# Products of the first group of a chunk made on GpSimd, with w replicated by DMA

### What is the reference?

```
xz = layernorm(x) @ in_proj_w ; u, z = split(xz)          # Din = 256
u  = silu(causal_conv4(u) + conv_b)
dt, B, C = split(u @ x_proj_w)                            # N = 16 states
delta = softplus(dt @ dt_proj_w + dt_proj_b)
h_t = exp(delta_t * A) * h_(t-1) + (delta_t * u_t) * B_t  # for each of 256 x 16 states
y_t = sum over n of h_t * C_t  + D * u_t
x  = x + residual + (y * silu(z)) @ out_proj_w
x  = x + (one of 8 experts per row, F = 512, blended with the row)
```

### What does the change do?

In chunks 1 to 7 the four products of group 0 are no longer made by VectorE. When w of the chunk is there, SyncE starts four DMAs that copy w of the first 32 channels to the four quarters of the partitions (`w_rep`, in the tile e). GpSimd multiplies that by the four B tiles in one instruction of 128x2048 (`mul_group`), in its order ahead of the carry copy of group 6 of the chunk before. The result lies in SBUF, in the tiles ln and relu of the softplus, and the four scans read it there and not in PSUM. TensorE's `spread_w` of group 0 is left out for these chunks. Since ln and relu hold the products until the first four scans are done, ScalarE makes them for the next chunk after tile 11 of da, where it was after tile 8.

```diff
--- before.py
+++ after.py
@@ -35,6 +35,8 @@
     K = G * J
     DA_RING, H_RING = 8, 16
     UZ = 3
+    DVE_MULS = K - J
+    SPREADS = G - 1
     PAD = TAPS - 1
     EARLY = 2 * CB
     assert DM == P and N == S * J and K % H_RING == 0 and 2 * N + R <= P
@@ -84,9 +86,11 @@
 
         xh = sb("xh", [P, CB, P])
         xn_t = sb("xn_t", [P, B * (PAD + L)])
-        ln = sb("ln", [P, HALVES, C])
-        relu = sb("relu", [P, HALVES, C])
+        ln_relu = sb("ln_relu", [P, 2, HALVES, C])
+        ln, relu = ln_relu[:, 0, :, :], ln_relu[:, 1, :, :]
+        dbu_pool = ln_relu[:, :, :, :].rearrange("p a h t -> p (a h) t")
         e = sb("e", [P, HALVES, C])
+        w_rep = e[:, 0, :]
         u = sb("u", [P, UZ, HALVES, C])
         zg = sb("zg", [P, UZ, HALVES, C])
         w = sb("w", [P, 2, HALVES, C])
@@ -165,6 +169,8 @@
         wrep_ready = sem("wrep_ready")
         exp_done = sem("exp_done")
         mul_done = sem("mul_done")
+        pool_mul_done = sem("pool_mul_done")
+        w_rep_landed = sem("w_rep_landed")
         scan_done = sem("scan_done")
         carry_saved = sem("carry_saved")
         hc_done = sem("hc_done")
@@ -214,6 +220,18 @@
         def xn_cols(f, shift):
             return at(f * C + (f // SEQ_CHUNKS) * PAD + shift, C)
 
+        def on_pool(f, k):
+
+            return k < J and not (isinstance(f, int) and f == 0)
+
+        def muls(f, k):
+
+            return DVE_MULS * f + k
+
+        def spreads(f, gr):
+
+            return SPREADS * f + gr
+
         def walk(eng, body):
 
 
@@ -244,12 +262,18 @@
                 sp.wait_ge(scr_written, 16 * n + 16)
                 if not isinstance(n, int) or n >= 2:
                     sp.wait_ge(consts_ready, 1)
-                    sp.wait_ge(mul_done, K * n - K)
+                    sp.wait_ge(mul_done, muls(n - 1, J))
                     sp.wait_ge(hc_done, K * n - K)
                 src = bc_scratch.rearrange("(j s) t -> s j t", s=S)
                 for st in range(S):
                     dst = bc_rep[DG * st:DG * st + DG, at(n % 2, 1), :, :].rearrange("p o j t -> p (o j) t")
                     sp.dma_start(dst, src[st:st + 1, :, :].broadcast_to([DG, 2 * J, C])).then_inc(bcrep_landed, 16)
+
+            def w_replicate(n):
+                sp.wait_ge(w_ready, n + 1)
+                for st in range(S):
+                    sp.dma_start(w_rep[DG * st:DG * st + DG, :],
+                                 w[0:DG, at(n % 2, 1), 0, :].rearrange("p o t -> p (o t)")).then_inc(w_rep_landed, 16)
 
             def delta_replicate(n):
                 sp.wait_ge(consts_ready, 1)
@@ -261,6 +285,8 @@
                     for st in range(S):
                         sp.dma_start(delta_rep[DG * st:DG * st + DG, gr, :],
                                      delta[DG * q:DG * q + DG, half, :]).then_inc(drep_landed[gr], 16)
+                    if gr == 1 and not (isinstance(n, int) and n == 0):
+                        w_replicate(n)
 
             bc_replicate(0)
             delta_replicate(0)
@@ -275,7 +301,8 @@
                     delta_replicate(f + 1)
             walk(sp, body)
 
-            sp.wait_ge(mul_done, K * (CHUNKS - 1))
+            sp.wait_ge(mul_done, muls(CHUNKS - 1, J))
+            sp.wait_ge(pool_mul_done, CHUNKS - 2)
             sp.wait_ge(hc_done, K * (CHUNKS - 1))
             sp.dma_start(w1_stage.rearrange("p e (c d) -> p e c d", c=FC),
                          W1.rearrange("e (c p) d -> p e c d", p=P)).then_inc(w1_in, 16)
@@ -341,14 +368,25 @@
                     g.tensor_tensor(d, d, relu[:, :, :], ALU.add).then_inc(delta_ready, 1)
                 else:
                     pool.wait_ge(delta_ready, n + 1)
-                    pool.wait_ge(wrep_ready, G * n - G)
+                    pool.wait_ge(wrep_ready, spreads(n - 1, 1))
                     g.tensor_tensor(w[:, at(n % 2, 1), :, :].rearrange("p o h t -> p (o h) t"), d,
                                     u[:, at(n % UZ, 1), :, :].rearrange("p o h t -> p (o h) t"), ALU.mult).then_inc(w_ready, 1)
+
+            def mul_group(n):
+
+                pool.wait_ge(w_rep_landed, 64 * n)
+                pool.wait_ge(bcrep_landed, 64 * n + 64)
+                pool.wait_ge(delta_ready, n + 1)
+                g.tensor_tensor(dbu_pool, w_rep.unsqueeze(1).broadcast_to([P, J, C]),
+                                bc_rep[:, at(n % 2, 1), 0:J, :].rearrange("p o j t -> p (o j) t"),
+                                ALU.mult).then_inc(pool_mul_done, 1)
 
             def body(f, first, second, finish):
                 for gr in range(G):
                     if 2 <= gr < 6 and second:
                         softplus_step(f + 1, gr - 2)
+                    if gr == 6 and second:
+                        mul_group(f + 1)
                     pool.wait_ge(scan_done, K * f + J * gr + J)
                     at0 = (J * gr) % H_RING
                     g.tensor_copy(carry[:, at(slot(f) + 1, 1), J * gr:J * gr + J].rearrange("p o k -> p (o k)"),
@@ -429,8 +467,8 @@
             def mul(f, k):
                 gr, j = divmod(k, J)
                 if j == 0:
-                    dve.wait_ge(wrep_ready, G * f + gr + 1)
-                if k == 0:
+                    dve.wait_ge(wrep_ready, spreads(f, gr) + 1)
+                if k == (0 if isinstance(f, int) and f == 0 else J):
                     dve.wait_ge(bcrep_landed, 64 * f + 64)
                 if not isinstance(f, int) or K * f + k >= 2:
                     dve.wait_ge(scan_done, K * f + k - 1)
@@ -441,12 +479,16 @@
             def scan(f, k):
                 gr, j = divmod(k, J)
                 dve.wait_ge(exp_done, K * f + k + 1)
-                dve.wait_ge(mul_done, K * f + k + 1)
+                if not on_pool(f, k):
+                    dve.wait_ge(mul_done, muls(f, k) + 1)
+                elif k == 0:
+                    dve.wait_ge(pool_mul_done, f)
                 if k % 8 == 0 and (not isinstance(f, int) or 4 * f + k // 8 >= 2):
                     dve.wait_ge(nsum_done, 4 * f + k // 8 - 1)
                 if j == 0 and (not isinstance(f, int) or f >= 1):
                     dve.wait_ge(carry_saved, K * f - K + J * gr + J)
-                v.tensor_tensor_scan(h[:, k % H_RING, :], da[:, k % DA_RING, :], dbu[k % 2][:, :],
+                v.tensor_tensor_scan(h[:, k % H_RING, :], da[:, k % DA_RING, :],
+                                     dbu_pool[:, k, :] if on_pool(f, k) else dbu[k % 2][:, :],
                                      carry[:, at(slot(f), 1), k], ALU.mult, ALU.add).then_inc(scan_done, 1)
 
             inner_variances(1, EARLY, BLOCKS)
@@ -479,8 +521,9 @@
                         gate(f - 1, 1)
                     if k == 26:
                         gate(f, 0)
-                    mul(f, k)
-                    mul(f, k + 1)
+                    if not on_pool(f, k):
+                        mul(f, k)
+                        mul(f, k + 1)
                     scan(f, k)
                     scan(f, k + 1)
             walk(dve, body)
@@ -561,6 +604,8 @@
             def softplus_parts(n):
                 for half in range(HALVES):
                     act.wait_ge(dmm_done, 2 * n + half + 1)
+                    if half == 0 and (not isinstance(n, int) or n >= 2):
+                        act.wait_ge(scan_done, K * n - K + J)
                     if half == 0 and (not isinstance(n, int) or n >= 1):
                         act.wait_ge(delta_ready, n)
                     a.activation(ln[:, half, :], pa[1 - half][:, :], ACT.Abs, bias=dt_bias[:, half:half + 1])
@@ -659,7 +704,7 @@
                         bc_out(f + 1)
                     if first and k == 6:
                         norm_out(f + 2)
-                    if second and k == 8:
+                    if second and k == 11:
                         softplus_parts(f + 1)
                     if second and k == 16:
                         softplus_logs(f + 1)
@@ -742,10 +787,10 @@
 
             def spread_w(f, gr):
                 half, q = divmod(gr, Q)
-                if gr == 0:
+                if gr == (0 if isinstance(f, int) and f == 0 else 1):
                     pe.wait_ge(w_ready, f + 1)
                 if not isinstance(f, int) or f >= 1 or gr >= 2:
-                    pe.wait_ge(mul_done, K * f + J * gr - J)
+                    pe.wait_ge(mul_done, muls(f, max(J * gr - J, J)))
                 t.matmul(w_ps[gr % 2][:, :], spread[:, q, :], w[:, at(f % 2, 1), half, :].rearrange("p o t -> p (o t)"),
                          start=True, stop=True).then_inc(wrep_ready, 1)
 
@@ -837,8 +882,6 @@
                 for gr in range(G):
                     if gr + 1 < G:
                         spread_w(f, gr + 1)
-                    elif second:
-                        spread_w(f + 1, 0)
                     if second and gr == 0:
                         project_bc_dt(f + 1)
                         if first:
```

### What did one profiled run look like?

One profiled execution on the slowest core, in us unless ns is written; L12 is line 12 of the kernel. 1 busy time (PEld: TensorE's weight loads), 2 busy tenths in 40 slices (PEclk: granted clock), 3 DMA queues, 4 the chain that ended last, 5 costly groups with the idle time before them and its releaser, 6 DMA issues. The chain is left out here.

```text
span 675.8 us, 8904 instructions
## 1 busy us (share of the span) xinstructions
PE 486.8 (72%) x1999; PEld 234.6 (35%) x1999; DVE 573.2 (85%) x976; ACT 384.9 (57%) x660; POOL 477.3 (71%) x282
## 2 busy tenths in 40 slices
PE   0896668877886986787698674777884614978883
PEld 0342212222331322233133221323441413977773
DVE  2469999999999999999999999999997592755553
ACT  1578955774785667577567656644551102656552
POOL 5504797698679769858967975996665444777774
PEclk9997879887987988799798786977897855999998
DMA  7074625404603531450362147147102497878760
GB/s 183 4 160 93 125 65 106 85 20 104 128 0 78 110 65 31 97 124 0 89 120 44 42 104 203 29 96 206 74 0 124 144 245 272 323 282 296 260 229 17
DMA packets 45965, 80.69 MB, mean 119 GB/s; under 512 B 9006, under 2 KB 18546, under 8 KB 45681
## 3 DMA queue, kind: packets, MB, share of 16 engines
q1 hardware_dynamic: 41408, 74.67, 41.0%
q0 software_dynamic: 2496, 4.76, 2.8%
q10 hardware_dynamic: 2032, 0.95, 0.7%
HBM read 31.46 MB, written 9.45 MB: 61 GB/s over the span
## 5 line engine op out<-in xcount | busy, mean ns | idle before, releaser
L449 DVE TENSOR_TENSOR_SCAN h<-da,carry,dbu 128x512 f32<-128x512 f32 x256 | 313.8, 1268 | 1.6 <-ACT da L608 1.6
L362 POOL TENSOR_TENSOR h<-h,bc_rep 128x2048 f32<-128x2048 f32 x64 | 289.9, 4529 | 12.6 <-POOL carry L354 12.6
L608 ACT ACTIVATE da<-delta_rep,a_rep 128x512 f32<-128x512 f32 x256 | 173.1, 716 | 98.2 <-DVE h L449 97.5
L437 DVE TENSOR_TENSOR dbu<-w_ps,bc_rep 128x512 f32<-128x512 f32 x256 | 163.5, 687 | 0.0
L767 PE MATMUL y_ps<-h,gather 128*32 128x512 f32 x512 | 137.8, 688 | 25.5 <-POOL h L362 25.5
L749 PE MATMUL w_ps<-w,spread 128*128 (+1 forms) x128 | 82.2, 728 | 71.4 <-DVE dbu L437 70.5
L767 PEld LDWEIGHTS y_ps<-h,gather 128*32 128x32 f32 x512 | 30.4, 125 | 138.7 <-issue 94.2
L354 POOL COPY carry<-h 128x4 f32 (+1 forms) x64 | 12.1, 189 | 83.0 <-DVE h L449 83.0
L712 PE MATMUL pa<-xn_t,w_tap 128*128 (+1 forms) x128 | 59.6, 612 | 1.6 <-ACT xn_t L531 1.0
L749 PEld LDWEIGHTS w_ps<-w,spread 128*128 128x128 f32 x128 | 22.8, 212 | 109.0 <-issue 69.5
L1103 POOL DMA_INDIRECT rows<-x_rows,id_in x39 | 38.2, 978 | 21.3 <-issue 10.7
(11 more groups left out here) (188 smaller groups left out, 614.5 us busy)
## 6 DMA issues: line engine op xcount, KB each, us to landing
now<-record SPq DMA_DIRECT2D x39, 579.0 KB, 3.8
bc_rep<-bc_scratch SPq DMA_DIRECT2D x32, 512.0 KB, 10.1
delta_rep<-delta SPq DMA_DIRECT2D x256, 64.0 KB, 2.0
record<-w_turned SPq DMA_DIRECT2D x2, 2048.0 KB, 11.0
x_rows<-x_ext SPq DMA_DIRECT2D x4, 532.0 KB, 8.5
x_ext<-in_L_attn_x SPq DMA_DIRECT2D x4, 512.0 KB, 9.8
xn_t<-in_L_ffn_W SPq DMA_DIRECT2D x1, 2048.0 KB, 9.5
w_turned<-xn_t SPq DMA_DIRECT2D x1, 2048.0 KB, 14.4
```

What stands on the lines that cost most here:

```text
L362: g.tensor_tensor(hk, hk, c_rep, ALU.mult).then_inc(hc_done, J)
L437: v.tensor_tensor(dbu[k % 2][:, :], w_ps[gr % 2][:, :], bc_rep[:, at(f % 2, 1), j, :].rearrange("p o t -> p (o t)"), ALU.mult).then_inc(mu ...
L449: v.tensor_tensor_scan(h[:, k % H_RING, :], da[:, k % DA_RING, :], dbu[k % 2][:, :], carry[:, at(slot(f), 1), k], ALU.mult, ALU.add).then_ ...
L608: a.activation(da[:, k % DA_RING, :], delta_rep[:, gr, :], ACT.Exp, scale=a_rep[:, gr, j:j + 1]).then_inc(exp_done, 1)
```

### How fast was the old version?

| | before |
|---|---|
| median of 3 runs | 676.22 us |
| profiled execution, its own time | 677.56 us |
| span of its profile | 675.8 us |
| VectorE busy | 573.2 us (85%) |
| TensorE busy | 486.8 us (72%) |
| GpSimd busy | 477.3 us (71%) |
| ScalarE busy | 384.9 us (57%) |

### What did the forecast say?

VectorE was taken to bound the chunks: 676.2 - 16.5 for products left out + 8 for new stalls = 667.7, put at 667 us, between 659.5 and 673. Chances: 0.88 faster by over 0.2%, 0.05 within 0.2%, 0.07 slower.

### Did it help?

The edit cost 5.1% of the run time.

The kernel after takes 711.22 us (median of 4 runs, 710.33 to 712.42) against 676.23 us before in the same series. The ratio is 1.051, with a 95% interval of 1.049 to 1.053: 5% slower, where 667 us had been forecast.

| | after | change |
|---|---|---|
| span | 708.6 us | +32.8 |
| VectorE busy | 606.4 us (86%) | +33.2 |
| GpSimd busy | 520.4 us (73%) | +43.1 |
| TensorE busy | 482.7 us (68%) | -4.1 |
| ScalarE busy | 386.7 us (55%) | +1.8 |

A forecast was written before the change was run, and what follows sets the result against it.

The forecast's parts named there:

- Leaving out 28 products saves 16.5 us on VectorE: VectorE, chunks 1 to 7: four products fewer in each, at about 0.59 us apiece, take off 16.5 us.
- Nothing is added if the scan takes as long with an SBUF operand: VectorE's scans of group 0: reading products in SBUF adds 0 us, provided a scan takes as long as before.
- GpSimd's product costs 4.53 us and is there in time: GpSimd, one added instruction a chunk: 4.53 us, ending at about 280.6, ahead of the chunk's start at 282.43.
- The bad case that the prediction named: Late w copies or growing GpSimd lag make scans wait 2.5 us more in seven chunks: about 685 us; slower had chance 0.07.
- The C products of groups 6 and 7 slip later: GpSimd behind its added product: group 7's C product ends near 290.3 instead of 287.6, against a chunk running 2.4 us earlier.
- The lateness of the sums costs about 8 us through the z projection and da, in chunks 1 to 5; chunks 6 and 7 keep their gain: TensorE's late sums delay z projection, ScalarE's zg and da: 1.5 to 2 us in each of chunks 1 to 5, 8 together.

### Why was the prediction wrong?

The main cause: moving the products from PSUM to SBUF gave the scans two SBUF inputs, and such a scan made almost no headway while GpSimd multiplied tiles of h by C, an instruction of 4.5 us that reads SBUF (a C product). In each of chunks 1 to 7 the four scans of the first group (group 0) met two C products. These 28 scans took 83.5 us in all, where four such scans with GpSimd held still took 4.79 us, which is 33.5 us for seven groups. That is 50 us lost. Against the 16.5 us of products no longer made by VectorE it leaves 33.5 us, and VectorE was busy 33.2 us longer and the span was 32.8 us longer. With nothing changed back but the place that the scans read (they then read old products, so the second term is not the reference's), the kernel took 670.7 us and not 711.2 (the kernel before took 679.5 beside it). These 40 us are about the 50 us of the collision less the 11 us that the scans then waited longer for other engines.

Point by point:

- *Leaving out 28 products saves 16.5 us on VectorE.* Right. The products' line fell from 163.5 to 145.3 us busy, 18.2 us of rows that overlap their neighbours a little. With the scans reading PSUM again, VectorE was busy 557.0 us against 573.2 before, which is 16.2 us less. The 0.59 us of a product came from a spacing of 3.54 us, which holds for the later pairs; the pair at 282.43 is 3.59 us ahead of its next.
- *Nothing is added if the scan takes as long with an SBUF operand.* This is the step that failed. It was set down as a condition and priced at nothing. The scan's length was right by itself (1.26 us with GpSimd held), but not beside GpSimd: 3.04 us on average, up to 5.46. The scans and products of the profile before could not show it, since all of them read one input in PSUM. It did show a C product that starts at 283.04 us, 0.6 us behind a chunk's first VectorE instruction, just where the new scans went. It also had one VectorE instruction in the experts' layer that looks much the same: 3.00 us beside a GpSimd instruction over the same tile, and ending 0.7 us behind it, where the VectorE instruction of the same width just ahead took 1.45 us. It has one SBUF tensor as input and not two, and no run tested it.

```profile
548.52 1.45 DVE L1211 TENSOR_TENSOR is_tile<-tile_of,tile_at 128x1248 f32<-128x1248 f32 x1
550.01 3.00 DVE L1215 TENSOR_SCALAR carried<-is_tile,part_of 128x1248 bf16<-128x1248 f32 x1
550.05 2.28 POOL L1094 TENSOR_TENSOR carried<-is_tile,block_of 128x1248 bf16<-128x1248 f32 x1 [3.93 <-DVE is_tile L1211]
```

- *GpSimd's product costs 4.53 us and is there in time.* Right: 4.52 us, and no scan waited for it. It began without idle time behind GpSimd's instruction ahead of it, the C product of group 5, so the copies of w were not late either. The bad case that the prediction named, late copies and late products at 685 us, did not come; the kernel was slower for another reason.
- *The C products of groups 6 and 7 slip later.* Right, and it mattered in a way that was not thought of. With the products made in SBUF by VectorE, and GpSimd on its old timetable, the kernel took 702.75 us: one C product a chunk met the scans, and 25 us were lost. With GpSimd's extra 4.5 us in front of them, two C products a chunk met them, and the loss was 50 us.
- *The lateness of the sums costs about 8 us through the z projection and da, in chunks 1 to 5; chunks 6 and 7 keep their gain.* Its size came out about right, and that was in part luck. In the kernel after it hardly showed: all its scans together waited 1.2 us for sums and not at all for da, probably because the slow scans gave the other engines time. It showed once the operand was back in PSUM with the rest of the change kept. The scans then waited 10.8 us more than before: 9.2 us of their 12.4 us were for the sums themselves, which free the ring of h, and only 3.1 us for da. Chunks 1 to 5 had 4.8 us of it, where 8 had been put down, and chunk 7, which was to keep its gain, had 6.9 us. The whole was 8.8 us faster than before, near the 9 us that had been forecast for the change (its ratio, 0.980 to 0.992, allows 5 to 14 us). So the sum was fair for a scan that doesn't collide, but by another route and in another chunk.

The Trainium skill has the rule, on the page "SBUF — State Buffer", section "Who interferes with whom": a VectorE instruction with two SBUF inputs contends with a GpSimd instruction that reads SBUF. The same page of the Trainium skill adds in section "SBUF: two separate sides" that whoever starts first holds the shared ports for the whole instruction. By that rule the prediction would have had the scans wait for the C products. The scans and C products agree in both directions: a scan that started 0.86 us into a C product (107.23 against 106.37) ended 1.08 us behind the product's end, and GpSimd's copy beside a scan took 1.12 us instead of 0.19. The prediction didn't draw on it.

The traces also show where that rule says too much. In the experts' layer of the kernel before, GpSimd raises tiles of 128x16 to a power, and both inputs lie in SBUF. VectorE's instructions beside it, these scans among them, have two SBUF inputs as well:

```profile
540.33 5.79 POOL L1092 TENSOR_TENSOR f_rstd<-f_var,f_half 128x16 f32<-128x16 f32 x2 [1.16 <-DVE f_var L1177]
...
542.33 1.04 DVE L1183 TENSOR_TENSOR_SCAN upto<-ones,block_count 128x32 f32<-128x32 f32 x8
543.40 0.42 DVE L1185 TENSOR_TENSOR more<-upto,rows_of 128x256 f32<-128x256 f32 x1
...
546.89 0.43 DVE L1200 TENSOR_TENSOR place<-place,onehot 128x256 f32<-128x256 f32 x1
```

None is stretched: the eight scans take 0.20 to 0.23 us each, and the instruction of 128x256 takes 0.42 us beside GpSimd and 0.43 us behind its end. The profile's spans on GpSimd are rough, but a wait for the power's end would have been over 2 us. So reading SBUF doesn't by itself make a GpSimd instruction hold VectorE off for its whole length. What sets this one apart from a C product (its size, its operation) is open.

What else stays open: whether a GpSimd instruction that only writes SBUF would leave such scans alone was not tried, nor was a place for GpSimd's work that keeps the C products away from group 0 without making the sums late.

### What carries over to other kernels?

When an operand moves from PSUM to SBUF, count the SBUF inputs of the instruction that reads it: with two of them on VectorE, look at what GpSimd does at that time. If it is a long product of the kind here, add its remaining run time to each VectorE instruction that would start during it, and look at both engines, since GpSimd is held up too. Here both were over 70% busy, and the moved products would have paid only if the scans could have read them beside a PSUM operand; that is inferred from the run with the old PSUM operand, no kernel with the right results did it. In the profile such a collision is no wait with a releaser but a longer instruction, so compare the shortest and longest of one form, not the mean.

### What did the runs show of the hardware?

- The collision blocks, it doesn't share: a scan with two SBUF inputs that started during one of GpSimd's C products of 4.5 us ended 1.08 to 1.09 us behind the product's end, however early it had started. That holds for all 14 such scans of the kernel after (3.58 to 5.46 us long) and all 7 with the products made in SBUF by VectorE. With no C product under way at its start such a scan took 1.25 us. A GpSimd copy of 128x4 elements took 1.12 us instead of 0.19 beside such a scan.
- Not every GpSimd instruction does this. VectorE's last instruction for a tile of rows in the experts' layer has two SBUF inputs, y and base; it took 350 to 353 ns all 39 times in the kernel before, and 38 of them ran beside a GpSimd DMA_INDIRECT of about 1 us. VectorE's instructions with two SBUF inputs beside GpSimd's powers of 128x16 were not longer either.
- A scan of 128x512 takes the same time from PSUM and SBUF when nothing collides: 1262 and 1259 ns (medians with GpSimd held during the four scans).
- GpSimd standing still is worse than colliding here: 730.4 us against 711.2 (1.074 and 1.051 of the kernel before in the same series), since the ring of h passed its delay on to VectorE.
